# A cross-attention and mixture-of-experts kernel: the router's logits formed from two shares, one phase fewer in the loop, and the last group normalised by transposes

**Trace summary.** How to read it: one execution, slowest core, us unless ns; L and a number is a source line. 1 busy time by engine, 2 the same in 40 slices (tenths; PEclk the granted TensorE clock), 3 DMA queues, 4 the chain that set the end, 5 groups by cost and what they waited for, 6 DMA issues and landing times.

```text
span 543.3 us, 7680 instructions
## 1 busy us (share of the span) xinstructions
PE 461.2 (85%) x2823; PEld 311.5 (57%) x2823; DVE 206.9 (38%) x590; ACT 151.6 (28%) x224; POOL 190.7 (35%) x306
## 2 busy tenths in 40 slices
PE   6797859899999999967253199999999999999995
PEld 3342223343434343423142188998999989898995
DVE  5854326356666665625243122113113131312111
ACT  0146514636464646444101111101011011011100
POOL 4672601707676766060616303211111102112212
PEclk9999969989999999969555589999999999999999
DMA  7993451723333333333402506006033060616000
GB/s 207 309 263 109 131 171 60 224 69 109 119 119 116 119 119 110 116 119 115 151 0 74 155 1 220 19 22 223 19 136 100 21 214 24 200 37 223 15 21 10
DMA packets 51658, 62.35 MB, mean 115 GB/s; under 512 B 4658, under 2 KB 41561, under 8 KB 51616
## 3 DMA queue, kind: packets, MB, share of 16 engines
q1 hardware_dynamic: 46560, 53.53, 31.6%
q0 software_dynamic: 3456, 7.26, 3.8%
q10 hardware_dynamic: 1600, 1.01, 0.7%
HBM read 32.17 MB, written 27.41 MB: 110 GB/s over the span
## 4 chain that ended last, share of the span: by engine, by line
PE 68%; DMA 11%; DVE 6%; issue 5%; SPq 4%; POOL 3%; ACT 2%; ACTq 0%; POOLq 0%; DVEq 0%
PE tps L1316 11%; PE wk L1326 10%; PE tps L1336 10%; PE wk L1344 10%; PE wk L1184 6%; DMA strips<-shared 6%; PE nat L1116 5%; PE wk L1168 4%; PE tps L1141 3%; PE wk L1096 3%; SPq L399 2%; DMA sums<-shared 2%; PE nat L1304 1%; PE tps L1138 1%; DMA attn_mem<-rsum 1%
## 5 line engine op out<-in xcount | busy, mean ns | idle before, releaser
L590 POOL DMA_INDIRECT out_x<-attn_mem,dest x40 | 39.1, 978 | 197.0 <-DVE attn_mem L1013 194.3
L625 ACT ACTIVATE shared<-tps,mask_key 77x1024 f32<-77x1024 f32 x64 | 67.6, 1105 | 23.6 <-PE tps L1141 23.6
L809 DVE TENSOR_REDUCE rowmax<-nat 128x8 f32<-128x616 f32 x58 | 46.2, 796 | 52.6 <-PE nat L1116 48.4
L1316 PE MATMUL tps<-shared,w_sb 128*128 128x256 f32 x256 | 58.2, 387 | 0.6 <-ACT shared L681 0.6
L1326 PE MATMUL wk<-w_sb,shared 128*128 128x256 f32 x256 | 57.7, 379 | 0.0
L1116 PE MATMUL nat<-kblk,qT 64*128 64x308 f32 x232 | 46.9, 479 | 11.5 <-DVE rowmax L809 11.5
L1336 PEld LDWEIGHTS tps<-shared,w_sb 128*128 128x128 f32 x480 | 56.0, 192 | 0.8
L1336 PE MATMUL tps<-shared,w_sb 128*128 128x128 f32 x480 | 56.0, 275 | 0.0
L1316 PEld LDWEIGHTS tps<-shared,w_sb 128*128 128x128 f32 x256 | 49.7, 195 | 8.0 <-issue 1.0
L1344 PE MATMUL wk<-w_sb,shared 128*128 128x256 f32 x240 | 54.3, 379 | 0.0
L1326 PEld LDWEIGHTS wk<-w_sb,shared 128*128 128x128 f32 x256 | 48.1, 190 | 6.2
(11 more groups left out here) (136 smaller groups left out, 521.9 us busy)
## 6 DMA issues: line engine op xcount, KB each, us to landing
w_sb<-in_w SPq DMA_DIRECT2D x16, 1024.0 KB, 7.9
strips<-shared SPq DMA_DIRECT2D x32, 256.0 KB, 3.8
slot_rows<-zeros SPq DMA_DIRECT2D x1, 5200.0 KB, 26.9
x_sb<-slot_rows SPq DMA_DIRECT2D x8, 650.0 KB
x_sb<-in_x SPq DMA_DIRECT2D x8, 512.0 KB, 9.1
attn_mem<-strips SPq DMA_DIRECT2D x32, 128.0 KB
attn_mem<-rsum SPq DMA_DIRECT2D x64, 64.0 KB
out_x<-base SPq DMA_DIRECT2D x8, 512.0 KB, 3.0
```

What stands on the lines that cost most here:

```text
L590: pool.indirect_dma_start(out_rows, bass.IndirectOffsetOnAxis(ap=dest[n % 2][:, c:c + 1], axis=0), y_sb[n % 2][:, c, :], None, bounds_chec ...
L625: act.activation(probsT[0:SK, r % 2, 2 * i:2 * i + 2, :], tps[0:SK, 2 * i:2 * i + 2, :], ACT.Exp, bias=mask_key[:, g // GPB:g // GPB + 1]) ...
L809: dve.tensor_reduce(rowmax[:, j, :, m, :], nat_heads(g, k), AX.X, ALU.max).then_inc(rowmax_ready, 1)
L1316: last = pe.matmul(tps[:, quarter, f * two:(f + 1) * two], w1_sb[n % 2][:, k, at * P:(at + 1) * P], tT_slots[n % 2][:, k, 0:two], start=(k ...
```

**Timings so far.**

| | before |
|---|---|
| median of 3 runs, us | 541.85 |
| profiled execution's own time, us | 545.13 |
| its span, first to last instruction, us | 543.3 |
| mean granted TensorE clock, share of full speed | 0.922 |
| PE busy, us | 461.2 (85%) |
| DVE busy, us | 206.9 (38%) |
| POOL busy, us | 190.7 (35%) |
| ACT busy, us | 151.6 (28%) |

**Computes.**

```python
def _layernorm(x):  return (x - mean(x)) / sqrt(var(x) + 1e-05)

x = x + (softmax(masked(q @ k.T / 4)) @ v) @ Wo.T + bo      # q from _layernorm(x); k, v from the context
t = _layernorm(x)
probs = softmax(t @ Wr)                  # (4096, 8)
idx, pmax = argmax(probs), max(probs)
pos = number of earlier tokens with the same idx
kept = pos < 640
eout = relu(rows_of_expert @ W1) @ W2    # per expert, over its kept tokens
x = x + where(kept, eout * pmax, t)
```

**Change tried.** The second layernorm's mean and scale are taken out of the router's product. The router weights are centred once (each column less its mean over the 256 features). The logits before scaling are then the sum of two shares: the centred router on the transposed normalised input `xnT` (multiplied by the token's first standard deviation), and the product of the output weights and the centred router, formed once, on the attention's normalised output, plus a constant. The choice of expert needs no second layernorm; its scale enters only ahead of the exponential that gives the gate. `second_norm`, its transposes and their copies are gone, and the choice moves from phase `o` to phase `r`, beside the projection. A phase `l` (first moments of the group after `a`) is added ahead; the loop runs over c = 0 to 6, and the last group has no `c` step there: its work and what is left of the two groups before it stand behind the loop. The last group's strips don't go through DRAM: they are transposed on TensorE, divided by their sums on the vector engine, and transposed back. The order of every engine's work within a step is dealt anew.

```diff
-EARLY = 2
+EARLY = 3
+LAST = NG - 1
...
-    for g in range(-2, NG + 2):
-        step(at(g + 2), at(g + 1), at(g), at(g - 1), at(g - 2))
+    for g in range(-3, LAST):
+        step(at(g + 3), at(g + 2), at(g + 1), at(g), at(g - 1), at(g - 2))
...
+            spread(LAST - 1)
...
+            second_rstd(LAST - 2)
+            dispatch(LAST - 2)
+            base_scales(LAST - 2)
+            rows_without_expert(LAST - 2)
+            free_rows(LAST - 2)
+            second_rstd(LAST - 1)
+            second_rstd(LAST)
+            dispatch(LAST - 1)
+            dispatch(LAST)
+            base_scales(LAST - 1)
+            rows_without_expert(LAST - 1)
+            base_scales(LAST)
+            rows_without_expert(LAST)
...
+            def copy_u(g):
+                wait(act, u_ps, g + 1)
+                act.copy(uT[:, g, :], wk[0 if g == 0 else 1][:, 0:P]).then_inc(u_ready, 1)
+            def bias_logits(g):
+                wait(act, lgT_ps, g + 1)
+                if g == 0:
+                    act.wait_ge(wowr_ready, 2)
+                act.activation(lgT[:, :], wk[1][:, 0:P] if g < LAST else tps[:, 2, 0:P], ACT.Identity, bias=lg_bias[:, 0:1]).then_inc(lgT_ready, 1)
+            def exp_logits(g):
+                wait(act, lsc_ready, g + 1)
+                act.activation(lexp[:, :, :], lsc[:, :, :], ACT.Exp).then_inc(lexp_ready, 1)
...
+            def centre_router():
+                dve.wait_ge(averages_ps, 1)
+                dve.tensor_tensor(wr_sb[:, :, 0:E], wr_sb[:, :, 0:E], nat[:, 0, None, 2 * SK:2 * SK + E].broadcast_to([P, KD, E]),
+                                  ALU.subtract).then_inc(wr_ready, 1)
+            def keep_output_weights():
+                dve.wait_ge(woT_ps, 1)
+                dve.tensor_copy(recip[:, 0, :], wk[0][:, :]).then_inc(woT_ready, 1)
+            def keep_router_products():
+                dve.wait_ge(wowr_ps, 1)
+                dve.wait_ge(consts_set, 1)
+                dve.tensor_copy(wowr_sb[:, :, 0:E], wk[0][:, 0:KD * E].rearrange("p (m e) -> p m e", m=KD)).then_inc(wowr_ready, 1)
+                dve.tensor_copy(lg_bias[:, :], wk[0][:, QUARTER:QUARTER + 1]).then_inc(wowr_ready, 1)
+            def normalise_strip(r):
+                m, par = r // 2, r % 2
+                bank = nat[:, r % 2, :].rearrange("p (t q x) -> p t q x", t=TPG, q=4)
+                wait(dve, strips_ps, r + 1)
+                wait(dve, attn_nat_ready, r)
+                dve.reciprocal(sums_nat[:, :, :], bank[:, :, :, DH]).then_inc(sums_step, 1)
+                wait(dve, sums_step, r + 1)
+                dve.tensor_tensor(attn_nat[:, :, m * P + par * HALF:m * P + (par + 1) * HALF].rearrange("p t (q d) -> p t q d", q=4),
+                                  bank[:, :, :, 0:DH], sums_nat[:, :, :, None].broadcast_to([P, TPG, 4, DH]), ALU.mult
+                                  ).then_inc(attn_nat_ready, 1)
+            def copy_first_back():
+                dve.wait_ge(attn_back_ps, 1)
+                dve.tensor_copy(attnC[LAST % 2][:, 0, :], nat[:, 0, :]).then_inc(attn_back_ready, 1)
...
-            def second_norm(g):
-                r = rows[g % 2]
-                wait(dve, rstd2_step, 8 * g + 8)
-                wait(dve, tT_ps, KD * g)
-                for j in range(TPG):
-                    last = dve.tensor_scalar(t_sb[:, j, :], r[:, j, 0:D], r[:, j, MEAN:MEAN + 1], r[:, j, RSTD:RSTD + 1],
-                                             ALU.subtract, ALU.mult)
-                last.then_inc(t_ready, 1)
+            def take_logits(g):
+                bank = wk[1][:, :] if g < LAST else tps[:, 2, :]
+                of_x, of_attn = (bank[:, i * P:(i + 1) * P].rearrange("p (t c) -> p t c", t=TPG)[:, :, 0:E] for i in range(2))
+                wait(dve, logits_ps, g + 1)
+                wait(dve, std1_ready, g + 1)
+                dve.tensor_tensor(scaled_u[:, :, :], of_x, std1[:, group(g)][:, :, None].broadcast_to([P, TPG, E]), ALU.mult
+                                  ).then_inc(z_step, 1)
+                wait(dve, z_step, g + 1)
+                dve.tensor_tensor(logits[:, :, :], scaled_u[:, :, :], of_attn, ALU.add).then_inc(logits_ready, 1)
...
+            def scale_logits(g):
+                wait(dve, rstd2_step, 8 * g + 8)
+                wait(dve, lexp_ready, g)
+                dve.tensor_tensor(lsc[:, :, :], lsh[:, :, :], rows[g % 2][:, :, RSTD:RSTD + 1].broadcast_to([P, TPG, E]), ALU.mult
+                                  ).then_inc(lsc_ready, 1)
...
+            masked_positions(LAST - 2)
+            place(LAST - 2)
+            invert_sums(LAST - 1)
+            scale_logits(LAST - 2)
+            gate(LAST - 2)
+            normalise_strip(0)
+            normalise_strip(1)
+            copy_first_back()
+            normalise_attn(LAST - 1)
+            add_residual(LAST - 1, 0)
+            normalise_strip(2)
+            take_logits(LAST - 1)
+            normalise_strip(3)
+            choose(LAST - 1)
+            add_residual(LAST - 1, 1)
+            masked_positions(LAST - 1)
+            place(LAST - 1)
+            second_stats(LAST - 1, 0)
+            second_stats(LAST - 1, 1)
+            second_moments(LAST - 1)
+            add_residual(LAST, 0)
+            second_stats(LAST, 0)
+            scale_logits(LAST - 1)
+            take_logits(LAST)
+            add_residual(LAST, 1)
+            second_stats(LAST, 1)
+            gate(LAST - 1)
+            second_moments(LAST)
+            choose(LAST)
+            masked_positions(LAST)
+            scale_logits(LAST)
+            place(LAST)
+            gate(LAST)
...
+            def router_of_x(g):
+                bank = wk[0 if g == 0 else 1]
+                if g == 0:
+                    pe.wait_ge(wr_ready, 1)
+                else:
+                    wait(pe, q_ready, KD * g + 1)
+                for k in range(KD):
+                    for j in range(TPG):
+                        last = pe.matmul(bank[j * QUARTER:(j + 1) * QUARTER, 0:P], wr_sb[:, k, :], xnT[:, k, j * P:(j + 1) * P],
+                                         start=(k == 0), stop=(k == KD - 1))
+                last.then_inc(u_ps, 1)
+            def transpose_output_weights(c):
+                wait(pe, attnU_ready, ROUNDS * c + 3)
+                for m in range(KD):
+                    for k in range(KD):
+                        at = (m * KD + k) * P
+                        last = pe.transpose(wk[0][:, at:at + P], wo_sb[:, m, k * P:(k + 1) * P], ident[:, :])
+                last.then_inc(woT_ps, 1)
+            def router_products():
+                pe.wait_ge(woT_ready, 1)
+                for m in range(KD):
+                    for k in range(KD):
+                        at = (m * KD + k) * P
+                        pe.matmul(wk[0][:, m * E:(m + 1) * E], recip[:, 0, at:at + P], wr_sb[:, k, 0:E],
+                                  start=(k == 0), stop=(k == KD - 1))
+                for k in range(KD):
+                    for j in range(TPG):
+                        last = pe.matmul(wk[0][j * QUARTER:(j + 1) * QUARTER, QUARTER:QUARTER + 1], wr_sb[:, k, :], bo_col[:, k:k + 1],
+                                         start=(k == 0), stop=(k == KD - 1))
+                last.then_inc(wowr_ps, 1)
...
+            def transpose_strips(r):
+                if r == 0:
+                    wait(pe, maxT_ready, NG)
+                elif r == 2:
+                    wait(pe, attn_back_ready, 1)
+                wait(pe, attnU_ready, ROUNDS * LAST + r + 1)
+                for j in range(TPG):
+                    last = pe.transpose(nat[:, r % 2, j * P:(j + 1) * P], attnU[:, r, j * P:(j + 1) * P], ident[:, :])
+                last.then_inc(strips_ps, 1)
+            def transpose_back(m):
+                wait(pe, attn_nat_ready, 2 * m + 2)
+                for j in range(TPG):
+                    last = pe.transpose(nat[:, m, j * P:(j + 1) * P], attn_nat[:, j, m * P:(m + 1) * P], ident[:, :])
+                last.then_inc(attn_back_ps, 1)
...
-            def transpose_t(g, n, c, r):
...
+            def router_of_attn(g, a, c):
...
+                for m in range(KD):
+                    for j in range(TPG):
+                        last = pe.matmul(bank[j * QUARTER:(j + 1) * QUARTER, 0:P], wowr_sb[:, m, :],
+                                         attnC[g % 2][:, m, j * P:(j + 1) * P], start=(m == 0), stop=(m == KD - 1))
...
+                pe.transpose(bank[:, 0:P], uT[:, g, :], ident[:, :])
+                pe.transpose(bank[:, P:2 * P], lgT[:, :], ident[:, :]).then_inc(logits_ps, 1)
...
                 if has(c):
                     scores(c, 0)
-                if has(n):
-                    query(n, 1)
+                    query(n, 1, c)
                     natural_scores(n, 0)
-                if has(c):
-                    weigh_values(c, 0, a, o)
-                if has(n):
+                    weigh_values(c, 0, a, n, r, o)
+                    if has(a):
```

(225 more changed lines are left out.)

316 lines of the change are left out of this document (174 added, 142 removed).

**Predicted.** In the loop TensorE was taken as close to full, with the sync queue allowing little more; the drain was the larger part. 541.85 less 7 (loop net of added work) less 22 (drain) gave 513 us, range 500 to 528.

**Outcome.** Change in run time: -2.5%.

The changed kernel takes 528.48 us (median of 4 runs, 527.3 to 531.11) against 542.37 us of the kernel before on the same chip: a ratio of 0.9748, 95% interval 0.9702 to 0.9793. It is 13.9 us faster; 29 had been forecast, and the time lies half a microsecond above the range.

The account below looks back on a forecast made before the run.

Parts of the forecast that it names:

- the drain: From the last group's first scores to the first expert's transposes: 56 us instead of 78, a gain of 22.
- the last attention copy: In the drain: expected some 18 us after the last group's first scores, with transposes in place of DRAM.
- The choice and gate: In the drain: expected about 18 us after the last attention copy, with no second norm ahead of the choice.
- the rest: End of the drain: two groups' scatters on GpSimd and the same load, 20 us forecast.
- the loop's term: Loop over groups: transposes and their waiting go, 2.3 us net per group; 2 us taken for about five steady steps, 10 us.
- The sync queue, forecast as the next limit: Loop: four waits of 2.9 us for stored strips per period; its only slack 2.2 us per group, waiting for GpSimd.
- The strongest way to end slower: One engine waits every step, seven steps take 4 us more each, drain gains nothing: about 570 us; chance of slower 0.04.
- The work added ahead of the loop: Ahead of the loop: averages and the first groups' router products cost about 3 us.
- The first three steps: Start of the loop: the prediction said the first two steps are held by slow DMA rounds and gain little.

**Why the direction was right and the size was not.**

**The main cause of the gain is the drain** between the last group's first scores and the first expert: 78.1 us became 59.2, 18.9 us less, while the whole profiled span fell by 16.8 (the other stretches together lost 2.1). The forecast for it was 22 us from two causes together, the last group's way through DRAM and the second norm ahead of the choice of expert. Both were right, and a run divides them. With the last group's strips put back through DRAM in the changed kernel the drain was 66.6 us: the transposes carry 7.3 us, and the router without the second norm, with the order that goes with it, 11.6. With the transposes alone in the kernel before, the time was 542.05 us against 542.08, no difference that can be told from none: the projection of the last group stood behind the older group's transposes and router and started 41.3 us after the last group's first scores, as late as before (40.8), though its strips were transposed back 36.6 us after them.

How the phase taken out shortens the chain is seen from the last residual to the first scatter of the last group. In the kernel before it was 16.5 us (the inverse deviation on GpSimd, normalised rows, transposes, two copies, router, choice):

```profile
280.35 0.69 DVE L848 TENSOR_TENSOR rows<-wk,x_sb 128x512 f32<-128x512 f32 x1 [3.67 <-PE wk L1184]
...
287.53 1.97 PE L1203 MATMUL wk<-ident,t_sb 128*128 128x128 f32 x8 [7.21 <-DVE t_sb L869]
...
296.89 1.09 POOL L523 DMA_INDIRECT slot_rows<-rows,slot  x1 [2.35 <-DVE rows L912]
```
With the strips through DRAM but the new router it was 7.3 us (277.85 to 285.13). In the changed kernel some of it is given back: the eight scatters of the last two groups run in one row on GpSimd from 274.32 to 284.4 us, behind the second norm of the last group, so the last group's first one starts 10.9 us after its last residual (268.69 to 279.59).

**The 3 us that the drain fell short** lie in its first part: the last attention copy was put 18 us after the last group's first scores, and came 23.9 us after them (232.63 to 256.49). The choice and gate followed 19.1 us later (18 forecast), and the rest took 16.3 us (20 forecast). What came late is the older group's attention, whose router product and projection stand in TensorE's order ahead of the last weighted values. It still went through DRAM, but the vector engine did not wait for that: it normalised at 248.04 us, directly behind a copy of the last group's transposed strips, which stands ahead in its order and had waited for TensorE:

```profile
247.43 0.69 DVE L951 COPY attn_mem<-nat 128x512 f32<-128x512 f32 x1 [0.75 <-PE nat L1414]
248.04 1.28 DVE L918 TENSOR_TENSOR attn_mem<-attn_mem 128x512 f32<-128x512 f32 x2
```
With the last group's strips put back through DRAM, which takes that copy away, the same normalising began when its DMAs had landed,

```profile
242.98 1.29 DVE L921 TENSOR_TENSOR attn_mem<-attn_mem 128x512 f32<-128x512 f32 x2 [6.80 <-DMA attn_mem<-rsum]
```
12.1 us after the last group's first scores instead of 15.4, and the last attention copy ended 19.9 us after them. So the transposes, put among the older group's work, gave 4.0 us back in this part. Some of it is the clock: the first half of the older group's projection took 3.75 us, against 1.97 for its second half and 1.97 for the same half with the strips through DRAM.

**The step that failed is the loop.** 10 us had been forecast for about five steady steps, from 1.4 us of transposes and 2.1 us of waiting for the normalised rows per group, both means over all eight groups. The loop as a whole gave 197.4 - 194.3 = 3.1 us in the profiled executions, less than executions differ by: the old loop took 193.1 us in the run with the transposes alone. And an undisturbed full step is as long as it was: 27.4 us from 95.18 and 26.9 us from 180.73, against 27.1 to 27.5 in the kernel before. The waiting that was averaged was not in the loop at all; a steady step of the kernel before had 1.3 to 1.7 us without TensorE work in all (27.14 less 25.82 and 27.47 less 25.81), less than the 2.1 us put down to this wait. The trace of the kernel before has TensorE idle ahead of these transposes three times, 17.2 us in all, each in the drain; two of them,

```profile
238.60 1.97 PE L1203 MATMUL wk<-ident,t_sb 128*128 128x128 f32 x8 [1.99 <-DVE t_sb L869]
...
264.00 1.97 PE L1203 MATMUL wk<-ident,t_sb 128*128 128x128 f32 x8 [7.96 <-DVE t_sb L869]
```
and the third, 7.21 us, is in the row at 287.53 above. So the waiting entered in the loop's term lay inside the drain's 78 us, from which another 22 us were forecast. In a steady step the same transposes came without a wait and at full clock:

```profile
184.85 1.09 PE L1203 MATMUL wk<-ident,t_sb 128*128 128x128 f32 x8
```
So a steady step gave up 1.09 us of transposes, and took on a second router product (0.6 us), a transpose (0.3) and some 0.2 for transposing the input in two pieces. TensorE's work in a step stayed as it was: its busy time was 25.8 us before and 25.5 to 25.7 us after, at full clock. That this work, and no queue, sets the step is shown by the query product done twice: 3.4 us more work made a step 3.4 us longer, and the kernel took 552.52 us. The sync queue, forecast as the next limit near 25 us a step, held up one step only, the one from 122.61 us (29.4 us long, TensorE no busier than in the others): the group's last strip was copied at 122.1 us, the queue, which waited for the round before until 123.8, fetched its sums at 124.4, the vector engine waited 3.5 us for them, and the row maxima behind them in its order began at 129.3. With the same loop and the last group's strips through DRAM this step took 27.8 us. Afterwards the queue waited for the scalar engine, 8.8 us between 124 and 232 us.

The Trainium skill's "Perfetto Trace Analysis" (Identifying the Most-Contended Engine) calls busy time a poor measure of how close TensorE is to its peak, since matmuls are pipelined. No run here measures that; what busy time did tell in this case is how full a step was: 25.5 of 26.9 us busy, and the doubled product was paid in full.

**The rest of the forecast.** The strongest way to end slower, one engine made to wait in every step, did come in small: TensorE now waits 0.6 to 1.3 us at the end of each step, for the vector engine, which chooses the experts before it adds the residual. With the count of earlier tokens moved past that wait a steady step was 0.7 us shorter, but the drain 3.7 us longer, and the kernel, at 529.23 us, no faster. The work added ahead of the loop cost 4.6 us, not 3 (2.4 against the run with the transposes alone, where the old start took 35.9 us). The first three steps, from which little was hoped, gave 6.0 us: the projection stands later in the step, and in the kernel before TensorE had stood 6.6 us ahead of the first one (70.8 to 77.4 us). That this wait is the reason was read from the traces and not tested; with the old loop in the run with the transposes alone these steps took 86.7 us, so 3.6 of the 6.0 is spread between executions.

By its terms the forecast was 22 + 10 - 3 = 29 us. Measured in the profiled executions, in the same order, it is 18.9 + 3.1 - 4.6, and 0.6 lost in the experts: 16.8. Of the 12.2 us that are missing, 6.9 are the loop's, 3.1 the drain's, 1.6 those of the work ahead of the loop, and 0.6 the experts'.

**What to carry to other kernels.**

A wait summed over a trace and divided by the number of groups is not a wait per step: look at when its instances fall (their start times) before it is put into a steady step's account. In a step where one engine is 95% busy, count what that engine loses and what it takes on, and expect no more than the difference. Where the end of a pipeline is a chain across engines, two cuts that each look worth ten microseconds may depend on each other: the one that is made behind a longer branch pays nothing until that branch is cut too. And work put ahead in an engine's order delays what stands behind it, even where the work itself is short.

**What the runs showed of the hardware.**

The granted clock fell within steps that are nearly full. In the changed kernel the step from 151.99 to 180.73 us had a mean granted clock of 0.94 and 27.14 us of TensorE time, against 25.49 in the next step with the same work; the clock was down at 0.50 soon after the step began, and TensorE had been idle 1.34 us just before it. With the count moved, two steps at 0.89 took 30.6 us where their neighbours at 1.00 took 26.2; there the clock fell behind waits of 1.13 and 1.12 us for the row maxima. A wait of that length did not always bring a fall: with the strips through DRAM TensorE was idle 1.29 us at the same place, 151.52 us, and the step behind it ran at 1.00. Eight projection products took 1.97 us at a granted clock of 1.00 and 3.75 to 3.78 at 0.50, which is the two levels of 2.4 and 1.2 GHz. The Trainium skill's "TensorE: Matmul & The Clock Gate" (Part 1: The HAM clock gate) says that there are only these two and that activity brings the higher one; the mean clock of the drain, 0.60 before and 0.77 after the change, with TensorE busy 43% of it in both, agrees with the levels, but shows that a stretch's busy share alone does not give its clock.
